# Experts' gate and up products with raw fp32 weight tiles as the stationary operand, and no split of expert weights

## The chip, the cores and the metric

One Trainium2 chip, 8 cores, every core with its own batch entry (512 tokens of 256 features) and a copy of all weights. The metric is the device time of the slowest core in microseconds (us), median of the runs. TensorE is written PE, its weight loads PEld, VectorE DVE, ScalarE ACT, GpSimd POOL, SyncE SP. MB and GB/s are decimal.

## What is computed

The output is x + A(xn) + F(xn), with xn the layer norm of x. A is a linear attention of 32 heads of 64 features (relu on q and k). F is a causal softmax attention of 16 heads of 16 features, followed by a mixture of 8 experts of which each token takes two:

```python
logits = x_flat @ Wr.T
top_logits, top_idx = jax.lax.top_k(logits, 2)
probs = jax.nn.softmax(top_logits, axis=-1)
hg = jnp.einsum('eih,th->eti', Wg, x_flat)     # I = 512, H = 256
hu = jnp.einsum('eih,th->eti', Wu, x_flat)
y = jnp.einsum('ehi,eti->eth', Wd, jax.nn.silu(hg) * hu)
return jnp.einsum('eth,te->th', y, cw)
```

All inputs and outputs are fp32.

## The kernel before, in words

Every engine runs its own list of steps, drawn from one common order (`order()`, with the string `SCHEDULE` written out by hand for the first part and a loop for the expert blocks from block FIRST = 4 on). A step is named by a word and its indices; each engine that takes part in it (`ENGINES`) does its share and then raises its own counter, and other engines wait for that counter (`w.on(engine, step)`). An engine works strictly in the order of its list. Results of TensorE go to a ring of R = 5 PSUM banks; the step that takes bank n waits until the user of n - 5 has been read out.

The first 225 us hold both attentions (the steps k, v, q, kv, o, oT, y of the linear one; S, E, T, AV of the softmax one), interleaved. Then the router picks two experts per token (`logits`, `top`, `rank`). `rank` gives each (token, choice) a place in NB = 15 blocks of 128 rows: blocks 0 to 7 belong to experts 0 to 7, blocks 8 to 14 to the expert that still has tokens over. Eight `scatter` steps on GpSimd write token rows to their places in DRAM (`x_places`), and SP reads the blocks back (`load_places`, L408 to L412).

Per expert block j the steps are:

- `ew` (GpSimd, L463 to L516): one DMA of the block's three weight matrices, 128 partitions of 3072 floats (1.57 MB), into one of RAW = 3 buffers (`SLOT`); blocks 8 and up take an indirect DMA.
- `ws` (L522, L734, L891, L1084): the weights are split. ScalarE writes the rounded part (`hi`, float32r) to `stack[0]` or `Wa[0]`, and GpSimd or VectorE writes `lo = raw - hi` to `stack[1]` or `Wa[1]`. Three steps per block: n = 0 gate (first 768 columns of the subtraction on GpSimd, the last 256 on VectorE), n = 1 up, n = 2 down (the last 256 columns of the copy on VectorE). In the profile qstack and kstack are the two parts of even blocks, Wa_hi and Wa_lo those of odd ones; raw_e, pv and tokens are the three raw buffers.
- `jT` (L706): two 128x128 transposes of the block's token rows; ScalarE writes the rounded part and VectorE the rest (into x2T_hi, x2T_lo).
- `G` and `U`: the token rows are stationary, the weights move, 512 columns; each is `products` (L542 to L549), three float32r products (hi hi, hi lo, lo hi) for each of 2 blocks of the contraction. ScalarE takes silu of G, VectorE multiplies U with it (L1102) into h.
- `hT` (L717): four transposes of h, split like jT into kq_hi and kq_lo.
- `dn`: three products for each of 4 blocks of the contraction, 256 columns; ScalarE scales the result with the token's share into yb (part of raw_a).
- `put` (GpSimd, L531): an indirect DMA adds the rows of yb to the output in DRAM. It waits until the put of the block before has landed.

A raw buffer may be loaded again when the splits of its last block are done:

```python
w.on("pool", ("ws", BEFORE[j], 0))
w.on("dve", ("ws", BEFORE[j], 2))
```

In the loop from block 4 on, the order of one block is G(j), U(j), jT(j+1), ws(j+1, 1), dn(j-1), ws(j+1, 2), hT(j), ew(j+4), ws(j+2, 0), put(j-1). SLOT is 0, 1, 0, 2, 1, 0, 2, 1, ...: block 2 follows block 0 in buffer 0, block 3 is the first in buffer 2 (which holds token data until the scatters are done).

## Time and profile before

| what | value |
|---|---|
| median of 3 runs | 375.85 us (375.15 to 378.93) |
| profiled execution, its own time | 378.94 us |
| its span, slowest core (core 5) | 377.0 us |
| busy of core 5: PE, PEld | 312.4 us (83%), 270.6 us (72%) |
| busy of core 5: DVE, ACT, POOL | 258.4 us (69%), 198.5 us (53%), 125.2 us (33%) |

The span runs from the first to the last instruction of a core. Busy shares are averages over the whole span. All rows below are from core 5 unless another core is named, and their times are counted from the start of that core's span. Matmuls are pipelined: the start times tell how fast they follow each other, the durations overlap.

### The profile page before, as it was taken

The page shows a single profiled execution, that of the slowest core. Times are in us where ns is not written, and L with a number is a line of the kernel's source. Part 1 is how long each engine was busy: PE and PEld are TensorE (multiplying, and loading weights), DVE is VectorE, ACT ScalarE, POOL GpSimd, SP SyncE. Part 2 cuts the span into 40 slices and gives each one's busy share as a digit, 9 for nine tenths or more (in the row PEclk, how much of TensorE's full clock was granted, in tenths as well). Part 3 has the DMA queues.
Part 4 walks back from the last instruction along what each step waited for, and adds up shares of the span by engine and source line. Part 5 has one row for each costly group of instructions (what it writes and reads, how often), then busy time and mean ns, then how long its engine had stood idle before and what let it go on. Part 6 is the DMA issues. An engine that isn't in the chain of part 4 may idle for free.

```text
span 377.0 us, 5808 instructions; the slowest of 8 cores (362.0 to 377.0 us)
## 1 busy us (share of the span) xinstructions
PE 312.4 (83%) x2253; PEld 270.6 (72%) x2253; DVE 258.4 (69%) x517; ACT 198.5 (53%) x385; POOL 125.2 (33%) x116
## 2 busy tenths in 40 slices
PE   0379549999999999999999999779986969778760
PEld 0259437887987888898988999767965757667650
DVE  4236614478786687786568988347598998999930
ACT  3434206487756566755557461235564876766620
POOL 5013200332300150220134401731255766767622
PEclk9878755599999999999999989959999999999986
DMA  7619999627982021130023311741479999998222
GB/s 110 197 69 233 120 118 122 151 83 180 147 134 77 30 84 30 30 83 2 2 56 86 111 58 33 246 90 23 162 250 231 301 273 268 290 250 287 39 28 28
DMA packets 23419, 48.17 MB, mean 128 GB/s; under 512 B 6368, under 2 KB 13536, under 8 KB 21472
## 3 DMA queue, kind: packets, MB, share of 16 engines
q1 hardware_dynamic: 18688, 21.18, 28.3%
q0 software_dynamic: 4704, 26.63, 26.2%
q8 instruction: 18, 0.29, 0.3%
q14 instruction: 9, 0.07, 0.1%
HBM read 40.02 MB, written 7.78 MB: 127 GB/s over the span
## 4 chain that ended last, share of the span: by engine, by line
PE 64%; DVE 14%; DMA 7%; SPq 5%; ACT 4%; POOL 3%; issue 2%; another core or an unknown queue 1%; POOLq 0%; ACTq 0%
PE ring L548 40%; PE scores L646 6%; PE ring L655 5%; DVE kstack L891 4%; DMA kstack<-stack_store 4%; DVE Wa_lo L891 3%; PE ring L611 3%; PE scores L649 3%; PE mixed L669 2%; PE ring L555 2%; SPq L375 2%; DMA raw_r<-wr 2%; PE ring L614 1%; DVE kq_lo L891 1%; POOL Wa_lo L522 1%
## 5 line engine op out<-in xcount | busy, mean ns | idle before, releaser
L482 POOL TENSOR_TENSOR Wa_lo<-raw_a,Wa_hi 128x512 fp32r<-128x512 f32 x32 | 40.9, 1291 | 171.6 <-ACT Wa_hi L734 171.5
L734 ACT ACTIVATE pv<-ring 128x512 f16<-128x512 f32 (+4 forms) x66 | 26.9, 443 | 32.1 <-PE ring L655 27.4
L734 ACT ACTIVATE kq_hi<-ring 128x512 fp32r<-128x512 f32 x47 | 28.1, 599 | 23.5 <-PE ring L548 19.3
L548 PE MATMUL ring<-Wa_hi,xT_hi 128*128 128x256 f32 x128 | 38.0, 297 | 0.7 <-DVE tokens L973 0.7
L548 PE MATMUL ring<-Wa_lo,xT_hi 128*128 128x256 f32 x128 | 36.5, 285 | 0.0
L548 PE MATMUL ring<-Wa_hi,xT_lo 128*128 128x256 f32 x128 | 36.5, 285 | 0.0
L990 DVE TENSOR_REDUCE minus_max<-scores 128x2 f32<-128x1024 f32 (+3 forms) x32 | 26.2, 819 | 14.6 <-PE scores L649 14.3
L531 POOL DMA_INDIRECT out<-raw_a,number_of x15 | 26.3, 1751 | 29.9 <-DMA out<-raw_a,number_of 22.2
L646 PE MATMUL scores<-kstack,qstack 64*128 64x512 f32 (+3 forms) x64 | 28.1, 439 | 8.5 <-DMA kstack<-stack_store 8.1
L734 ACT ACTIVATE sc<-scores,minus_max 128x512 f32<-128x512 f32 (+3 forms) x64 | 30.3, 531 | 8.7 <-DVE minus_max L990 8.6
L994 DVE TENSOR_TENSOR pv<-ring,pv 128x512 f16<-128x512 f32 (+3 forms) x64 | 28.9, 483 | 4.1 <-ACT pv L734 4.0
L611 PE MATMUL ring<-v,kq_hi 128*128 128x260 f32 x64 | 20.3, 377 | 6.8 <-DVE kq_lo L941 6.8
L548 PEld LDWEIGHTS ring<-Wa_hi,xT_hi 128*128 128x128 f32 x128 | 24.9, 195 | 0.9 <-DVE tokens L973 0.9
L655 PE MATMUL ring<-ident,sc 128*128 128x128 f32 x160 | 25.3, 291 | 0.0
L548 PEld LDWEIGHTS ring<-Wa_lo,xT_hi 128*128 128x128 f32 x128 | 24.9, 194 | 0.0
L548 PEld LDWEIGHTS ring<-Wa_hi,xT_lo 128*128 128x128 f32 x128 | 24.8, 194 | 0.0
L646 PEld LDWEIGHTS scores<-kstack,qstack 64*128 64x128 f32 x64 | 12.3, 192 | 15.5 <-DMA kstack<-stack_store 8.4
L734 ACT ACTIVATE Wa_hi<-raw_a 128x512 fp32r<-128x512 f32 x32 | 19.6, 633 | 5.5 <-DMA raw_a<-wa 4.8
L555 PE MATMUL ring<-ident,tokens 128*128 128x128 f32 x88 | 13.5, 290 | 8.9 <-DVE tokens L919 8.5
L548 PE MATMUL ring<-kv_hi,kq_hi 128*128 128x130 f32 x64 | 19.1, 298 | 0.8 <-DVE kv_lo L891 0.8
L548 PE MATMUL ring<-kv_lo,kq_hi 128*128 128x130 f32 x64 | 19.0, 297 | 0.0
L548 PE MATMUL ring<-kv_hi,kq_lo 128*128 128x130 f32 x64 | 19.0, 297 | 0.0
(245 smaller groups left out, 981.9 us busy)
## 6 DMA issues: line engine op xcount, KB each, us to landing
raw_a<-wa SPq DMA_DIRECT2D x32, 256.0 KB, 3.5
raw_e<-we POOLq DMA_DIRECT2D x3, 1536.0 KB
pv<-we POOLq DMA_DIRECT2D x3, 1536.0 KB, 7.8
tokens<-we POOLq DMA_DIRECT2D x2, 1536.0 KB, 7.9
qstack<-stack_store SPq DMA_DIRECT2D x16, 128.0 KB, 13.7
kstack<-stack_store SPq DMA_DIRECT2D x16, 128.0 KB, 14.8
x_places<-zeros SPq DMA_DIRECT2D x1, 1920.0 KB, 16.1
raw_a<-x_places SPq DMA_DIRECT2D x15, 128.0 KB, 4.3
```

The lines of the kernel that those rows point to most:

```text
L482: last = nc.gpsimd.tensor_tensor(chunk_weight(1, c, j).rearrange("p c n -> p (c n)"), raw_a[:, j, :], chunk_weight(0, c, j).rearrange("p c ...
L531: pool.indirect_dma_start(out=out, out_offset=bass.IndirectOffsetOnAxis(ap=number_of[:, j:j + 1], axis=0), in_=yb[:, j % YR], in_offset=No ...
L548: last = nc.tensor.matmul(to, left(a, c), right(b, c), start=n == 0, stop=n == len(pairs) - 1)
L555: last = nc.tensor.transpose(to[:, t * P:(t + 1) * P], src[:, t, c * P:(c + 1) * P], ident[:])
L611: last = nc.tensor.matmul(to[:, 0:4 * VW], left, v_both[:, t, :, heads, :], start=t == 0, stop=t == NT - 1)
L646: nc.tensor.matmul(scores[:, j, 0:(i + 1) * P], qstack[rows, hp, i * P:(i + 1) * P], kstack[rows, hp, 0:(i + 1) * P], start=True, stop=False)
L649: last = nc.tensor.matmul(scores[:, j, i * P:(i + 1) * P], ident_16[:], mask[:], start=False, stop=True)
L655: last = nc.tensor.transpose(to[:, kb * P:(kb + 1) * P], sc[:, slot, j, kb * P:(kb + 1) * P], ident[:])
L734: return nc.scalar.activation(to, src, func, **kw)
L891: return nc.vector.tensor_tensor(to, src, hi.bitcast(F32), ALU.subtract)
L990: last = nc.vector.tensor_reduce(minus_max[:, n % 2, :], scores[:, :, 0:(i + 1) * P], AX.X, ALU.max, negate=True)
L994: last = nc.vector.tensor_tensor(pT[1][:, slot, j, 0:(i + 1) * P], src[:, 0:(i + 1) * P], pT[0][:, slot, j, 0:(i + 1) * P], ALU.subtract)
```

## The change

The expert weights are used as they land, in plain fp32. Gate and up are computed transposed: for each of the IC = 4 slices of 128 intermediate features and each of the DC = 2 slices of the contraction, a 128x128 tile of raw weights is the stationary operand and the transposed tokens jT (128 columns, now one fp32 copy by VectorE, in a ring of TOP = 2 that lies in pv) move. Their product with silu is hT directly, so that hT's transposes and its split go. Down takes the four slices of hT as stationary operand and moves 256 columns of raw weights. All `ws` and `hT` steps go, with `block_weight`, `gate_up`, `down` and `columns`.

```diff
-SLOT = [0, 1] + [(0, 2, 1)[j % 3] for j in range(NB - 2)]
+SLOT = [j % RAW for j in range(NB)]
...
-        "ew": [("ew", j) for j in range(FIRST + 4)],
-        "ws": [("ws", j, n) for j in range(FIRST + 1) for n in range(3)] + [("ws", FIRST + 1, 0)],
+        "ew": [("ew", j) for j in range(FIRST + RAW - 1)],
...
-        more = j + 1 < NB
-        out += [("G", j), ("U", j)] + [("jT", j + 1), ("ws", j + 1, 1)] * more
-        out += [("dn", j - 1)] + [("ws", j + 1, 2)] * more + [("hT", j)] + [("ew", j + 4)] * (j + 4 < NB)
-        out += [("ws", j + 2, 0)] * (j + 2 < NB) + [("put", j - 1)]
+        out += [("G", j), ("U", j)] + [("jT", j + 1)] * (j + 1 < NB)
+        out += [("dn", j - 1)] + [("ew", j + RAW - 1)] * (j + RAW - 1 < NB) + [("put", j - 1)]
...
-                        w.on("pool", ("ws", BEFORE[j], 0))
-                        w.on("dve", ("ws", BEFORE[j], 2))
+                        w.on("pe", ("dn", BEFORE[j]))
...
-                    w.on("pool", ("ws", j, 0))
-                    w.on("dve", ("ws", j, n))
-                    last = products(to, lambda a, c: jT[a][:, j % XR, c, :], lambda b, c: gate_up(b, j, n)[:, c, :], DC)
-                elif kind == "hT":
+                    pe.wait_ge(raw_e_in[SLOT[j]], 16 * USE[j])
+                    weights = raw_weight(j, n, DC)
+                    for i in range(IC):
+                        for c in range(DC):
+                            last = nc.tensor.matmul(to[:, i * P:(i + 1) * P], weights[:, c, i * P:(i + 1) * P], jT[:, j % TOP, c, :],
+                                                    start=c == 0, stop=c == DC - 1)
+                elif kind == "dn":
                     j = s[1]
                     w.on("dve", ("U", j))
+                    weights = raw_weight(j, 2, IC)
                     for c in range(IC):
-                        last = nc.tensor.transpose(to[:, c * P:(c + 1) * P], h[:, j % 2, c * P:(c + 1) * P], ident[:])
-                elif kind == "dn":
-                    j = s[1]
-                    w.on("dve", ("hT", j))
-                    w.on("dve", ("ws", j, 2))
-                    last = products(to[:, 0:D], lambda a, c: hT[a][:, j % NT, c, :], lambda b, c: down(b, j)[:, c, :], IC)
+                        last = nc.tensor.matmul(to[:, 0:D], hT[:, j % 2, c * P:(c + 1) * P], weights[:, c, :],
+                                                start=c == 0, stop=c == IC - 1)
...
-                    last = rest(jT[1][:, j % XR], src[:, 0:D].rearrange("p (c s) -> p c s", c=DC), jT[0][:, j % XR])
+                    w.on("pe", ("U", j - TOP) if j >= TOP else ("AV", *UNITS[-1]))
+                    last = nc.vector.tensor_copy(jT[:, j % TOP], src[:, 0:D].rearrange("p (c s) -> p c s", c=DC))
```

The end of `SCHEDULE` is written anew without `ws` and `hT`:

```diff
-    o o W o AV S o AV T E T kv T T kv AV W AV W W foT q foT kh q oT oT ws W yf yf o rms o o o xm v v k mT mT oT oT
-    ws k logits y rank ew ws y top q ew scatter scatter kv kv q v scatter k scatter kh v scatter k scatter scatter
-    scatter o o W ws o kv o kv ws q q kh oT oT W jT o o o o G jT U oT oT G jT ws hT y y U ew ew places ws ws dn hT
-    ws res ws ws G dn jT jT U ew ws put ws G hT U ew ws dn ws put ew hT ws put
+    kv T T kv AV W AV W W foT q foT kh q oT oT W yf yf o rms o o o xm v v k mT mT oT oT k logits y rank ew y top q
+    scatter scatter kv kv q v scatter k scatter kh v scatter k scatter scatter scatter ew o o W o kv o kv q q kh oT oT
+    W jT o o o o G jT U oT oT G jT y y U places dn ew res G dn ew jT jT U put G U dn ew put put
```

Blocks 0 and 1 are loaded ahead of the scatters, block 2 behind them, block 3 behind dn(0), and each block j + 2 behind dn(j - 1).

## Rows read from the trace of the kernel before

**Rows 1.** View of all cores: span, mean granted clock; the dies' medians.

```profile
core 5: 377.0 us, clock 0.915
...
die 0 (median of its cores): 364.8 us, clock 0.948
die 1 (median of its cores): 373.2 us, clock 0.932
```

**Rows 2.** Windows view, 300 to 340 us: busy of each engine, clock, DMA share, GB/s.

```profile
core 5: us, PE busy (x) PEld busy (x) DVE busy (x) ACT busy (x) POOL busy (x), PEclk, DMA share, GB/s
300.00:340.00 40.00, 30.93 (x179) 25.69 (x178) 36.45 (x42) 27.67 (x42) 27.49 (x18) 1.00 0.98 275
```

**Rows 3.** Groups by line and form, 270 to 377 us: busy us, mean ns.

```profile
L891 DVE TENSOR_TENSOR kstack<-raw_e,qstack 128x1024 fp32r<-128x1024 f32 x6 | 8.4, 1405 | 0.6 <-ACT qstack L734 0.5
...
L1102 DVE TENSOR_TENSOR sc<-ring,sc 128x512 f32<-128x512 f32 x14 | 9.6, 683 | 3.1 <-PE ring L548 3.1
```

**Rows 4.** Timeline of POOL: start us, us, what; issues of weight loads.

```profile
260.43 0.58 POOL L511 DMA_DIRECT2D tokens<-we  x1
...
300.22 1.00 POOL L513 DMA_INDIRECT raw_e<-we,weight_row  x1 [0.59 <-DVE kq_lo L891]
...
313.91 0.99 POOL L513 DMA_INDIRECT pv<-we,weight_row  x1 [0.27 <-issue]
...
340.64 0.97 POOL L513 DMA_INDIRECT raw_e<-we,weight_row  x1 [0.53 <-DVE kq_lo L891]
```

**Rows 5.** Timeline of PE, one block: gate, transposes, down, transposes.

```profile
316.91 0.48 PE L548 MATMUL ring<-qstack,x2T_hi 128*128 128x512 f32 x1 [0.94 <-ACT qstack L734]
...
319.31 0.39 PE L548 MATMUL ring<-kstack,x2T_hi 128*128 128x512 f32 x1
319.55 0.40 PE L548 MATMUL ring<-qstack,x2T_lo 128*128 128x512 f32 x1
...
321.32 0.28 PE L548 MATMUL ring<-Wa_lo,kq_hi 128*128 128x256 f32 x1
321.44 0.28 PE L548 MATMUL ring<-Wa_hi,kq_lo 128*128 128x256 f32 x1
321.56 0.60 PE L717 MATMUL ring<-ident,sc 128*128 128x128 f32 x4
```

**Rows 6.** Timeline of PEld: weight loads where 130 columns move.

```profile
242.02 0.19 PEld L548 LDWEIGHTS ring<-kv_hi,kq_lo 128*128 128x128 f32 x1
242.13 0.19 PEld L548 LDWEIGHTS ring<-kv_hi,kq_hi 128*128 128x128 f32 x1
```

**Rows 7.** Windows view of 1 us each, columns as in rows 2; one load alone.

```profile
263.00:264.00 1.00, 1.00 (x6) 0.81 (x5) 0.21 (x1) 0.76 (x2) 0.00 (x0) 1.00 0.91 205
264.00:265.00 1.00, 1.00 (x10) 0.85 (x9) 0.69 (x2) 0.04 (x1) 0.00 (x0) 1.00 0.93 393
265.00:266.00 1.00, 1.00 (x8) 0.87 (x7) 0.62 (x2) 1.00 (x2) 0.00 (x0) 1.00 1.13 467
266.00:267.00 1.00, 1.00 (x8) 0.82 (x7) 0.88 (x2) 0.26 (x2) 0.00 (x0) 1.00 1.04 442
```

**Rows 8.** Timeline of ACT: the first copy of block 10's weights.

```profile
324.29 1.06 ACT L734 ACTIVATE qstack<-pv 128x1024 fp32r<-128x1024 f32 x1 [0.84 <-DMA pv<-we,weight_row]
```

**Rows 9.** Timeline of PE: the first product of dn(0).

```profile
274.31 0.28 PE L548 MATMUL ring<-qstack,kq_hi 128*128 128x256 f32 x1
```

**Rows 10.** The chain of waits that ended last, its end.

```profile
366.17 0.48 ACT raw_a L734
366.65 0.17 issue
366.82 3.85 DMA out<-raw_a,number_of
...
371.20 1.78 POOLq L155
```

**Rows 11.** Timeline of PE on core 5, then core 0; clock of core 5.

```profile
247.88 0.56 PE L611 MATMUL ring<-v,kq_hi 128*128 128x260 f32 x1 [4.85 <-DVE kq_lo L941]
...
258.54 0.30 PE L548 MATMUL ring<-kv_hi,kq_hi 128*128 128x130 f32 x1 [0.75 <-DVE kv_lo L891]
...
250.98 0.30 PE L548 MATMUL ring<-kv_hi,kq_hi 128*128 128x130 f32 x1 [0.82 <-DVE kv_lo L891]
...
245.00:255.00 10.00, 7.12 (x28) 6.69 (x29) 4.97 (x17) 3.57 (x6) 3.29 (x2) 0.50 0.41 86
```

More of the change, by code:

```diff
@@ L139, in takes_part @@
         return s[2] % 2 == 1
-    if s[0] == "ws":
-        return e in ("act pool dve", "act dve", "act dve")[s[2]].split()
     return e in ENGINES[s[0]].split()
@@ L255, in program, with raw_weight @@
         frec = sb("frec", [P, GH])
-        def block_weight(a, j, n):
-            if j % 2 == 0:
-                return stack[a][:, n * EW:(n + 1) * EW].rearrange("p (c n) -> p c n", c=2)
-            halves = Wa[a][:].rearrange("p (c n) -> p c n", n=EW // 2)
-            return (halves[:, 0:2], halves[:, 2:6:3], halves[:, 6:8])[n]
-        def raw_weight(j, n):
-            return raw_e[SLOT[j]][:, n * EW:(n + 1) * EW].rearrange("p (c n) -> p c n", c=2)
-        def gate_up(a, j, n):
-            return block_weight(a, j, n)
-        def down(a, j):
-            flat = block_weight(a, j, 2).rearrange("p c n -> p (c n)")
-            return flat.rearrange("p (c n) -> p c n", c=IC)
-        def columns(part, start, end):
-            return part.rearrange("p c n -> p (c n)")[:, start:end]
+        def raw_weight(j, n, blocks):
+            return raw_e[SLOT[j]][:, n * EW:(n + 1) * EW].rearrange("p (c n) -> p c n", c=blocks)
         free_a = raw_a[:].rearrange("p a n -> p (a n)")
@@ L516, in _ @@
                     continue
-                elif kind == "ws":
-                    j = s[1]
-                    w.on("act", s)
-                    hi, lo = (columns(block_weight(a, j, 0), 0, POOL_TO) for a in range(2))
-                    last = nc.gpsimd.tensor_tensor(lo, columns(raw_weight(j, 0), 0, POOL_TO), hi.bitcast(F32), ALU.subtract)
                 elif kind == "put":
@@ L757, in step @@
                     last = copy(chunk_weight(0, c, j).rearrange("p c n -> p (c n)"), raw_a[:, j, :])
-                elif kind == "ws":
-                    _, j, n = s
-                    act.wait_ge(raw_e_in[SLOT[j]], 16 * USE[j])
-                    if j == 0:
-                        w.on("pe", ("S", *UNITS[-1]))
-                    elif j == 1:
-                        for piece, c in ((("k", CH - 2), ("v", CH - 2)), (("q", CH - 2), ("k", CH - 1)), (("v", CH - 1), ("q", CH - 1)))[n]:
-                            w.on("pe", (piece, c, 1))
-                    else:
-                        w.on("pe", (("G", "U", "dn")[n], j - 2))
-                    hi, raw = block_weight(0, j, n), raw_weight(j, n)
-                    if n == 2:
-                        hi, raw = columns(hi, 0, ACT_TO), columns(raw, 0, ACT_TO)
-                    last = copy(hi, raw)
                 elif kind == "xT":
@@ L839, in step @@
                     last = copy(expgap, gap, ACT.Exp)
-                elif kind == "jT":
-                    j = s[1]
-                    w.on("pe", ("U", j - XR) if j >= XR else ("logits",))
-                    last = copy(jT[0][:, j % XR], src[:, 0:D].rearrange("p (c s) -> p c s", c=DC))
                 elif kind == "G":
@@ L1077, in step @@
                     last = nc.vector.tensor_copy(place[:], place_f[:])
-                elif kind == "ws":
-                    _, j, n = s
-                    hi, lo, raw = block_weight(0, j, n), block_weight(1, j, n), raw_weight(j, n)
-                    if n == 0:
-                        hi, lo, raw = (columns(part, POOL_TO, EW) for part in (hi, lo, raw))
-                    elif n == 2:
-                        link(nc.vector.tensor_copy(columns(hi, ACT_TO, EW), columns(raw, ACT_TO, EW)))
-                    last = rest(lo, raw, hi)
                 elif kind == "places":
@@ L1100, in step @@
                     if j >= 2:
[L1101 to L1105 removed]
+                        w.on("pe", ("dn", j - 2))
+                    last = nc.vector.tensor_tensor(hT[:, j % 2, :], src, silu[:, j % 2, :], ALU.mult)
                 last.then_inc(progress["dve"], 1)
```

36 lines of the change are left out of this document (10 added, 26 removed).

## The prediction

> **What bounds the kernel now.** I read the view of all cores first [rows 1]: cores 4 to 7 take some 8 us longer than cores 0 to 3, so the slowest core (377.0 us) carries something that a whole die shares. The change touches only the last stage, from about 262 us (the first expert block's gate product) to the end, so I went there next. In the window from 300 to 340 us [rows 2] VectorE is busy 36.5 of 40 us, TensorE 30.9, ScalarE 27.7, GpSimd 27.5, and the DMA engines are at a share of 0.98 with 275 GB/s. Two resources are near their limit at once, VectorE and the DMAs. The groups of that stage [rows 3] show why VectorE is: each block's weights (128 x 3072 floats) are split into a rounded part and a rest, with a 128x1024 subtraction of 1.4 us on average for most of it, besides 0.68 us for the gated product. The issues of the weight loads on GpSimd's timeline [rows 4] give the period: block 8's load is issued at 300.22, block 14's at 340.64, six periods, 6.74 us each. TensorE's own work in one is about 4.9 us, and it waits for splits, 0.94 us ahead of one block's gate [rows 5].
>
> **What TensorE does per block, before and after.** In [rows 5] a product with 512 moving columns starts 0.24 us after the one before, one with 256 columns 0.12 us. Twelve of the first (gate, up), twelve of the second (down), six transposes of 0.11 us: 2.8 + 1.4 + 0.65 = 4.9 us.
> After, gate and up are 8 plain fp32 products each, 128 stationary and 128 moving columns, down is 4 products with 256 moving columns, and there are 2 transposes; the 4 of h go. No row shows a plain fp32 product, so I bound one.
> - From below: if it cost one pass, as the split products do, it would be bound by its weight load. Loads follow each other every 0.11 us where only 130 columns move [rows 6]; take 0.115. Block: 16 x 0.115 + 4 x 0.12 + 0.22 = 2.5 us.
> - From above: four passes (two halves of each operand), each with its own load: 4 x 0.115 = 0.46 us. Block: 16 x 0.46 + 4 x 0.47 + 0.22 = 9.5 us.
> - What I take: both halves of the weights are loaded once, and the moving columns pass four times. Two loads are 0.23 us; four passes of 128 columns, at half of the 0.12 us of 256 [rows 5], are 0.23 us too and lie beside them. Down: 4 passes x 0.12 = 0.47 us. P = 16 x 0.23 + 4 x 0.47 + 0.22 = 5.8 us per block.
> The Trainium skill (FP8 and Floating Point Precision, TensorE Precision Notes) has true fp32 as four passes through the array, the high and low halves in all pairs. By that rule a block is one of the last two cases, never the first; the trace of before can't say which, as it has none.
>
> **What goes.** All weight splits: on VectorE two thirds of its work per block (left: the copy of jT, 0.4, and the gated product, 0.7), on ScalarE three copies, on GpSimd the first part's subtraction, and both operations of hT. After that these three engines can't bound: GpSimd keeps one weight issue (1.0 us) and one put (1.6 us) per period. TensorE's waits for splits go, and with them the second bound of now. Between 205 and 256 us the splits of blocks 0 and 1 lie beside a TensorE that works without a gap but for one stall (below): worth nothing.
>
> **What is late next: the load of block j+2.** Before, a buffer was free when its weights were split, about a block ahead of the products. After, it is free when the down product of its block ended, and the load of block j+2 is issued then. With three buffers: load j+2 is issued at the end of dn(j-1), that is P after G(j) starts; it has to land by G(j+2). So two periods hold P and one load L: T = (P + L)/2, or P if that is longer, or the DMA's own time per block.
> L I read twice. Alone: issued at 260.43 [rows 4], the bytes move from 263.2 to 267.2 at 393 to 467 GB/s [rows 7]; with 1.57 MB that is 2.7 us ahead and 4.1 us of transfer, L = 6.8. In the full stage: issued at 313.91 [rows 4], ScalarE begins on it at 324.29, having waited for exactly that DMA [rows 8]: L = 10.4, at 275 GB/s for every core. In the new stage a core has little more than one load in flight and asks for 1.83 MB per period (weights, gathered rows, put): at T = 7.1 that is 258 GB/s, between the two states. I take L = 8.4, so T = (5.8 + 8.4)/2 = 7.1 us, against 6.74. The period gets longer by 0.36 us although TensorE's waits for splits go.
> The Trainium skill (DMA: Bandwidth & Descriptors, on what a DMA's time is made of) gives one software-issued DMA about 2.0 us plus its bytes at 436 GB/s: an estimate of 5.6 us, with the issue 6.2. The lone load's row comes near to it, the loaded one doesn't; by that rule T would be 6.0 and the time 366 us, which is the first rival below, priced there from rows.
>
> **The sum, on core 5's clock.** Until G(0) nothing changes. Block 2's load waits now for the scattered rows (issued about 246.5, landed by 254, needed at 277: no cost); before it was issued at 233. dn(0) started at 274.31 [rows 9]. After: four gate/up halves cost 16 x 0.23/2 = 1.84 instead of 1.4 us each, one hT (0.44) goes: 274.3 + 1.8 - 0.4 = 275.7, dn(0) ends at 277.5. Block 3's load is issued there (before: 270.56, when its buffer had long been split) and lands at 284.5, with L = 7 as the stage is still empty. TensorE is done with G(2), dn(1), two jT and U(2) at 283.5, so it waits 1 us; U(3), dn(2) end at 290. G(4) 290, G(5) waits for the load issued at 290: 297.3; G(6) at 303.5. Then periods of 7.1: G(14) at 303.5 + 8 x 7.1 = 360.3. G, U, dn(13) take 5.7 us, dn(14) ends at 367.8; before it ended at 366.1.
> The tail goes by puts: put(13) is issued at 366.5, put(14) can't be before the other landed, 4.6 us later, and from put(13)'s issue to the end are 10.2 us, as before [rows 10]. End: 376.7, against 377.0. The profiled execution took 378.94 us, so 378.6 after; the median of the runs shown is 375.85, 0.8% below it, and I carry the difference over: 375.5, rounded 376 us. The gain of the tail (no splits behind the last load) is eaten by slower periods ahead of it.
>
> **A stall that may go.** TensorE of core 5 stands still for 4.85 us before 247.88, and all cores of die 1 have such a gap, none of die 0 [rows 11]; from 245 to 255 us the granted clock is 0.5 (1.2 GHz). The same product starts at 258.54 on core 5 and at 250.98 on core 0. Nothing that the profile shows releases it. It falls in a time when block 2's load (issued at 233) and the eight scatters are under way, and the change moves that load. If the gap goes, 7.5 us go with it: 368. I don't count it, for want of a cause.
>
> **Rivals.**
> - Faster: with no second load in flight and gaps on every core, loads land as the lone one did, L = 6.8, T = 6.3. G(14) comes 8 x 0.8 = 6.4 us earlier, 369 us. For it: [rows 7]; against it: bytes per block are the same, and all cores still ask for them. The stall's end gives the same number; both together 362. Chance of either: 0.27.
> - Slower: a plain fp32 product costs more than two loads. Place: TensorE in every block. Each 0.01 us per product adds 0.16 to P and 0.08 to T; from 0.36 us on (P = 7.9) TensorE alone sets the period. At 0.33: P = 7.4, T = 7.9, 385 us. At 0.46: 14 blocks of 9.5 us behind each other from U(1)'s end, 283, dn(14) ends at 409, and with 6.5 us of put 415, on the scale of the median 414. For it: no row shows how loads and passes overlap when one product has several. Chance: 0.15 for each of the two.
> - The DMAs are the bound anyway and the order hides nothing: then T is 1.83 MB at 275 to 300 GB/s = 6.1 to 6.7 us, and the time 367 to 372. It is covered by the first rival's range.
>
> **How the numbers follow.** The forecast has 0.35, its own range 371 to 381; the faster rivals 0.27, the slower ones 0.30; 0.08 is for what I don't see. About 1% is what can be told from no change. Faster by over 1% (under 372): 0.27 and a bit of the forecast and the rest, 0.33. Slower by over 1% (over 379.6): 0.30 and the upper end of the forecast, 0.39. Within: 0.28. The range reaches from both faster rivals together, 362, to past the first of the slow ones, 396; the 0.46 case is left out.
>
> **What would show it.** Right: products of plain fp32 0.23 us apart; in each period from block 5 on TensorE waits about 1.3 us for the DMA of the weights; VectorE busy under 2 us per block; landing 8 to 9 us after issue; DMA share under 0.95. Wrong: no DMA wait at all on TensorE (then P is the bound, slower rival), landing near 7 us (faster rival), or dn(0) not near 275.7 us plus or minus the stall of die 1.

## The result, and the profile after

The changed kernel takes 404.53 us (median of 10 runs, 402.87 to 407.6), the kernel before 377.75 us beside it (10 runs, 375.15 to 383.15). The ratio is 1.0715, with a 95% interval from 1.0648 to 1.0782: slower by 7%. 376 us with a range up to 396 was forecast. The profiled execution took 406.24 us. In some runs of every kernel here the cores of one die get a lower clock and the run takes some per cent longer; where such runs pull a median in the experiments, the lowest runs are named beside it.

The view of all cores after, the three lines that answer to [rows 1]:

```profile
core 6: 404.5 us, clock 0.911
...
die 0 (median of its cores): 398.1 us, clock 0.917
die 1 (median of its cores): 396.9 us, clock 0.912
```

Both dies got slower, and their old difference of 8 us is gone. The windows view of the slowest core, with the columns of [rows 2], from the last stage:

```profile
300.00:340.00 40.00, 29.52 (x183) 27.49 (x181) 4.78 (x9) 4.75 (x9) 11.70 (x10) 0.86 0.66 190
340.00:380.00 40.00, 32.94 (x209) 31.35 (x210) 5.11 (x10) 4.88 (x9) 11.85 (x9) 0.84 0.70 218
```

VectorE fell from 36.45 to 4.78 us, ScalarE from 27.67 to 4.75: what the change removes is removed. But no engine is near a limit now. From 300 to 340 us TensorE is idle for a quarter of the time, the DMA share fell from 0.98 to 0.66, and the granted clock from 1.00 to 0.86. In such a stage something waits for something else most of the time. TensorE's timeline shows what (start us, us, what, and in brackets the idle time ahead and its releaser). Each plain fp32 product is recorded as two instructions, so x32 is the 16 products of a block's gate and up, x16 those of one of them, and x8 the four of a down product; block 4's x32 starts at 302.31:

```profile
273.86 1.89 PE L686 MATMUL ring<-raw_e,sc 128*128 128x256 f32 x8
...
292.18 0.69 PE L671 MATMUL ring<-ident,raw_a 128*128 128x128 f32 x2 [12.70 <-DMA raw_a<-x_places]
292.66 3.62 PE L679 MATMUL ring<-pv,tokens 128*128 128x128 f32 x16
...
302.31 3.73 PE L679 MATMUL ring<-pv 128*128 128x128 f32 x32
305.88 0.38 PE L671 MATMUL ring<-ident,raw_a 128*128 128x128 f32 x2
306.10 1.89 PE L686 MATMUL ring<-raw_e,sc 128*128 128x256 f32 x8
310.66 5.44 PE L679 MATMUL ring<-pv,tokens 128*128 128x128 f32 x32 [2.67 <-DMA tokens<-we]
...
322.71 6.68 PE L679 MATMUL ring<-pv,raw_e 128*128 128x128 f32 x32 [4.67 <-DMA raw_e<-we]
...
331.18 3.73 PE L679 MATMUL ring<-pv 128*128 128x128 f32 x32
...
341.71 5.75 PE L679 MATMUL ring<-pv,tokens 128*128 128x128 f32 x32 [4.86 <-DMA tokens<-we,weight_row]
...
349.25 3.73 PE L679 MATMUL ring<-pv,raw_e 128*128 128x128 f32 x32
...
358.16 5.44 PE L679 MATMUL ring<-pv 128*128 128x128 f32 x32 [3.23 <-DMA pv<-we,weight_row]
...
365.38 3.73 PE L679 MATMUL ring<-pv,tokens 128*128 128x128 f32 x32
...
373.18 5.40 PE L679 MATMUL ring<-pv,raw_e 128*128 128x128 f32 x32 [2.12 <-DMA raw_e<-we,weight_row]
...
380.37 3.73 PE L679 MATMUL ring<-pv 128*128 128x128 f32 x32
...
388.17 3.81 PE L679 MATMUL ring<-pv,tokens 128*128 128x128 f32 x32 [2.12 <-DMA tokens<-we,weight_row]
```

Three things are to be seen. Ahead of jT(4), at 292.18, TensorE waits 12.70 us for the token rows, not for weights. From block 6 on, the wait for weights comes in a lump at every second block, and the block between has none. (This is core 6. Other cores show the lumps too, but some of them wait at several blocks in a row.) And behind most lumps the same 32 instructions take 5.4 to 6.7 us, where 3.73 us is their time at a granted clock of 1.00 (2.4 GHz). The windows view (columns as in [rows 2]) has the clock at 0.50 (1.2 GHz) in the 4 us behind the wait ahead of G(6), and at 1.00 in G(7), which had no wait:

```profile
322.70:324.70 2.00, 1.99 (x9) 2.00 (x10) 0.00 (x0) 0.00 (x0) 0.27 (x1) 0.50 1.02 401
324.70:326.70 2.00, 2.00 (x12) 2.00 (x11) 0.00 (x0) 0.20 (x1) 1.31 (x1) 0.50 0.91 355
...
331.20:334.70 3.50, 3.50 (x33) 3.50 (x32) 0.00 (x0) 1.07 (x2) 2.57 (x2) 1.00 0.57 126
```

GpSimd's timeline, which issues loads (L482, L484) and puts (L496), tells why:

```profile
276.05 0.57 POOL L482 DMA_DIRECT2D raw_e<-we  x1 [17.13 <-PE ring L686]
276.63 2.37 POOL L503 TENSOR_TENSOR acc<-acc,xn 128x1024 f32<-128x1024 f32 x1
279.57 0.55 POOL L482 DMA_DIRECT2D pv<-we  x1 [0.57 <-PE ring L671]
292.56 1.67 POOL L496 DMA_INDIRECT out<-raw_a,number_of  x1 [12.45 <-DMA out<-acc]
...
312.34 1.58 POOL L496 DMA_INDIRECT out<-raw_a,number_of  x1 [7.10 <-DMA out<-raw_a,number_of]
313.35 1.18 POOL L482 DMA_DIRECT2D raw_e<-we  x1
...
331.62 0.99 POOL L484 DMA_INDIRECT tokens<-we,weight_row  x1 [5.60 <-PE ring L686]
...
349.69 0.98 POOL L484 DMA_INDIRECT pv<-we,weight_row  x1 [4.78 <-PE ring L686]
...
365.82 0.98 POOL L484 DMA_INDIRECT raw_e<-we,weight_row  x1 [4.27 <-PE ring L686]
...
380.81 0.98 POOL L484 DMA_INDIRECT tokens<-we,weight_row  x1 [4.74 <-PE ring L686]
```

and SyncE's queue:

```profile
279.03 0.39 SPq L393 DMA_DIRECT2D out<-acc  x1
279.46 56.02 SPq L384 DMA_DIRECT2D raw_a<-x_places  x9
```

The chain of waits that ended last has the landing of that store:

```profile
279.03 12.73 DMA out<-acc
```

`res` (L503), the sum that the output starts from, stands behind block 3's load in GpSimd's list, and that load waits for dn(0). So the store of the sum (`out<-acc`) is issued at 279.03, beside two weight loads (276.05, 279.57), and lands 12.7 us later. The rows of block 4 are issued right behind it on SyncE, and TensorE gets them at 292.18. Put(0) waits for the store too (12.45 us). Later, block 6's load leaves GpSimd at 313.35 although dn(3), which frees its buffer, ended near 307.9: GpSimd stood at a put that waited for the one before (7.10 us).

### The profile page after: what moved, and what is told of

Its sections match the earlier page's. It is cut to its first block, busy times and chain, and to the rows that moved or that the text cites. A ratio compares the mean times of both kernels' runs of the same rounds, so it can differ in the third digit from the quotient of the medians.

```text
span 404.5 us, 6007 instructions; the slowest of 8 cores (392.7 to 404.5 us)
## 1 busy us (share of the span) xinstructions
PE 324.2 (80%) x2433; PEld 291.5 (72%) x2433; DVE 183.5 (45%) x442; ACT 146.1 (36%) x310; POOL 93.7 (23%) x101
## 4 chain that ended last, share of the span: by engine, by line
PE 54%; DMA 24%; issue 8%; SPq 6%; POOL 3%; DVE 1%; ACT 1%; POOLq 0%; another core or an unknown queue 0%; ACTq 0%
PE ring L513 30%; DMA out<-raw_a,number_of 10%; DMA raw_a<-wa 5%; PE scores L611 5%; PE ring L679 4%; PE ring L620 4%; SPq L347 4%; DMA out<-acc 3%; PE ring L576 3%; PE scores L614 2%; PE ring L520 2%; PE mixed L634 2%; DMA tokens<-we,weight_row 2%; DMA raw_e<-we,weight_row 2%; DMA raw_r<-wr 2%
## 5 line engine op out<-in xcount | busy, mean ns | idle before, releaser
L1031 DVE TENSOR_TENSOR sc<-ring,sc 128x512 f32<-128x512 f32 x15 | 10.4, 690 | 85.8 <-PE ring L679 85.8
L496 POOL DMA_INDIRECT out<-raw_a,number_of x15 | 23.8, 1585 | 52.2 <-DMA out<-raw_a,number_of 34.7
L611 PE MATMUL scores<-kstack,qstack 64*128 64x512 f32 (+3 forms) x64 | 26.9, 420 | 9.5 <-DMA kstack<-stack_store 9.1
L699 ACT ACTIVATE sc<-ring 128x512 f32<-128x512 f32 x15 | 9.0, 597 | 66.4 <-PE ring L679 65.1
L926 DVE TENSOR_REDUCE minus_max<-scores 128x2 f32<-128x1024 f32 (+3 forms) x32 | 26.2, 818 | 14.5 <-PE scores L614 14.2
L679 PE MATMUL ring<-pv,tokens 128*128 128x128 f32 x160 | 24.3, 322 | 9.7 <-DMA tokens<-we,weight_row 7.0
L679 PEld LDWEIGHTS ring<-pv,tokens 128*128 128x128 f32 x160 | 23.7, 237 | 10.9 <-issue 10.8
L679 PE MATMUL ring<-pv,raw_e 128*128 128x128 f32 x160 | 24.4, 323 | 6.8 <-DMA raw_e<-we 4.7
L679 PEld LDWEIGHTS ring<-pv,raw_e 128*128 128x128 f32 x160 | 23.9, 239 | 7.6 <-issue 7.5
L699 ACT ACTIVATE kq_hi<-ring 128x512 fp32r<-128x512 f32 x32 | 19.2, 601 | 23.2 <-PE ring L513 22.7
L699 ACT ACTIVATE raw_a<-ring,share_of 128x256 f32<-128x256 f32 x15 | 7.1, 474 | 51.7 <-PE ring L686 48.5
## 6 DMA issues: line engine op xcount, KB each, us to landing
kstack<-stack_store SPq DMA_DIRECT2D x16, 128.0 KB, 12.7
```

The lines of the kernel that those rows point to most:

```text
L496: pool.indirect_dma_start(out=out, out_offset=bass.IndirectOffsetOnAxis(ap=number_of[:, j:j + 1], axis=0), in_=yb[:, j % YR], in_offset=No ...
L611: nc.tensor.matmul(scores[:, j, 0:(i + 1) * P], qstack[rows, hp, i * P:(i + 1) * P], kstack[rows, hp, 0:(i + 1) * P], start=True, stop=False)
L679: last = nc.tensor.matmul(to[:, i * P:(i + 1) * P], weights[:, c, i * P:(i + 1) * P], jT[:, j % TOP, c, :], start=c == 0, stop=c == DC - 1)
L699: return nc.scalar.activation(to, src, func, **kw)
L926: last = nc.vector.tensor_reduce(minus_max[:, n % 2, :], scores[:, :, 0:(i + 1) * P], AX.X, ALU.max, negate=True)
L1031: last = nc.vector.tensor_tensor(hT[:, j % 2, :], src, silu[:, j % 2, :], ALU.mult)
```

## The experiments

Runs of one group ran on one chip and share their runs of the kernel before.

**Group 1 (before: 382.06 us, 7 runs).** e1 moves `res` ahead of block 3's load, nothing else:

```diff
-    W jT o o o o G jT U oT oT G jT y y U places dn ew res G dn ew jT jT U put G U dn ew put put
+    W jT o o o o G jT U oT oT G jT y y U places res dn ew G dn ew jT jT U put G U dn ew put put
```

> Changed kernel with the step res (the sum that SP's base store waits for) moved ahead of block 3's weight load in the common order, so ahead of it in GpSimd's list. Theory A (the stall of jT(4)): in the changed kernel res stood behind a load that waits for dn(0), so base store and the rows of block 4 queued behind two weight loads; now TensorE's wait of 12.7 us ahead of jT(4) falls under 2 us and the time falls by 9 to 12 us, to 393 to 396. Rival (the loads of blocks 3 and 4 land no earlier than that anyway): the wait only moves from jT(4) to G(3), the time falls by under 4 us.

Measured: 400.14 us (397.81 to 400.69, 4 runs). TensorE of its slowest core:

```profile
283.27 0.44 PE L671 MATMUL ring<-ident,raw_a 128*128 128x128 f32 x2 [2.73 <-DMA raw_a<-x_places]
...
289.80 6.29 PE L679 MATMUL ring<-pv,raw_e 128*128 128x128 f32 x32 [4.30 <-DMA raw_e<-we]
```

The store, now issued ahead of both loads, landed in 3.8 us instead of 12.7, and the wait ahead of jT(4) fell from 12.70 to 2.73 us, as the store's place says. But G(3) now waits 4.30 us for weights issued at 277.12 and used at 289.80: 12.7 us for a load that shares the DMAs with a second load and the rows. The 12.70 us had covered the late load of block 3. So the store's place is worth about 4 us on the traces' clock (G(5) starts at 306.38 us, in the changed kernel at 310.66; in the mean of the eight cores at 302.3 instead of 307.5), not the 9 to 12 us of theory A; its rival said under 4.

e2 puts `put` ahead of `ew` in GpSimd's order:

```diff
-        out += [("dn", j - 1)] + [("ew", j + RAW - 1)] * (j + RAW - 1 < NB) + [("put", j - 1)]
+        out += [("dn", j - 1), ("put", j - 1)] + [("ew", j + RAW - 1)] * (j + RAW - 1 < NB)
```

> Changed kernel with put(j-1) ahead of the weight load of block j+2 in the loop from block 4 on. Theory B (the put chain): a weight load's issue stands behind a put that waits for the landing of the put before, 8 us because that put goes behind a weight load; with the put first it lands in 4 to 5 us and blocks nobody, the load is issued 2.1 us after the end of dn: time from G(5) to G(14) falls from 77.5 to 70 to 74 us, the time by 3 to 7 us. Rival C (period = (P + L)/2 with no part of the puts): every load is issued 2.1 us later, the period grows by 1 us, the time by 9 us.

Measured: 427.18 us (426.18 to 437.09, 4 runs). Both forecasts missed: it is some 22 us slower than the changed kernel. A load now leaves 2.84 us after its buffer is free, instead of 0.44. From G(6) to G(14) the stage takes 79.7 us (327.00 to 406.66), 19.9 a pair of blocks, where the changed kernel takes 65.5 (16.4 a pair). 2.4 us more of issue became 3.5 us more per pair; the loads of blocks 8, 10, 12 and 14 also took 9.4 us from issue to use in the mean, where the changed kernel's took 8.3. With three buffers every microsecond ahead of a load's issue is on the path.

e3 takes out the puts of blocks 0 to 13, whose rows then miss the experts' share:

```diff
+                    if j < NB - 1:
+                        continue
                     w.on("act", ("dn", j))
```

> Changed kernel without the puts of blocks 0 to 13 (the output lacks their rows; only the last put is issued, and ScalarE's and SP's waits for the others go). Theory B: without the chain of puts the period of blocks 5 to 14 falls from 8.6 to 7.1 to 7.4 us, as (P + L)/2 has it, the time by 11 to 14 us plus 4 us at the tail, to 386 to 390. Rival C (the loads alone set 8.6, because they land late in the contention of eight cores): the period stays over 8.2, the time falls by the tail only, 4 to 6 us. Under both the wait ahead of jT(4) stays near 12 us.

Measured: 396.75 us (395.7 to 399.82, 4 runs). The wait ahead of jT(4) is still 12.73 us; from G(5) to G(14) it is 68.6 us (312.25 to 380.88), against 77.5, or 7.6 us a block: between what theory B (7.1 to 7.4) and rival C (over 8.2) said. The puts cost some 9 us of the slowest core's stage, and 8 us in the mean of the eight cores (73.6 and 65.9 us), by their waits or by their bytes.

e4 gives the weights five buffers instead of three (the two more lie where qstack and kstack were, which are free after the last scores), so that block j + 4 is loaded when dn(j - 1) ended; blocks 2 and 3 are now loaded ahead of the scatters, like block 1:

```diff
-RAW = 3
+RAW = 5
```

> Changed kernel with five weight buffers instead of three (two in the space of qstack and kstack, free after the last scores), blocks 1 to 3 loaded from 210 us on. Theory D (depth: the load of a block is asked for one period ahead only): TensorE waits for no weights, products follow each other, the period is TensorE's 5.8 or the DMA's 6.1 to 6.7 us, the time falls to 372 to 380. Theory B alone: the order of load and put is as it was, each put still lands 8 us after a load, so the period stays 8 and the time falls by under 8 us. The wait ahead of jT(4) stays or grows under both, as its cause is untouched.

Measured: 391.53 us (389.17 to 395.31, 4 runs). Its windows view, and the last issues on GpSimd:

```profile
300.00:340.00 40.00, 40.00 (x309) 38.56 (x308) 7.33 (x14) 8.02 (x15) 14.01 (x11) 1.00 0.72 211
```

```profile
373.06 1.55 POOL L500 DMA_INDIRECT out<-raw_a,number_of  x1 [3.02 <-DMA out<-raw_a,number_of]
377.51 1.55 POOL L500 DMA_INDIRECT out<-raw_a,number_of  x1 [2.89 <-DMA out<-raw_a,number_of]
381.86 1.55 POOL L500 DMA_INDIRECT out<-raw_a,number_of  x1 [2.81 <-DMA out<-raw_a,number_of]
```

TensorE is busy for all 40 us at a clock of 1.00 and takes 5.52 us a block: with more buffers the waits and the clock's fall go together, as theory D has it. It is done near 370, but the puts, each behind the landing of the one before, end only at 387. A new bound took over, which theory D had left out; its 372 to 380 us was missed by 12 us. The jT(4) wait (11.83 us) stayed.

**Group 2 (before: 376.43 us, 7 runs).** f0 is the changed kernel again: 406.31 us (404.44 to 423.38, 5 runs; the lowest three 404.44, 405.8 and 406.31).

> The changed kernel as it is, for comparison on the chip of this group: 1.07 of the kernel before, about 403 to 409 us where before is at 378 to 382.

f1 puts together five buffers, `put` ahead of `ew`, `res` ahead of the loads, and the rows of blocks 4 and 5 read ahead of the store:

```diff
+            for j in range(XR, XR + 2):
+                load_places(j)
             w.on("pool", ("res",))
             sp.dma_start(rows(out[0:S]), acc[:]).then_inc(base_stored, 16)
```

> Five weight buffers; res ahead of the load behind dn(0); the rows of blocks 4 and 5 fetched ahead of the base store; block 4's weights loaded behind the last W of GpSimd, not right behind the scatters; put ahead of the weight load in every block. If depth, the stall of jT(4) and the put chain are the whole story: TensorE's expert part is 15 blocks of 5.5 us with no wait over 1 us, the last put lands about 7 us behind the last down product, the time is 362 to 370 us, faster than both kernels. If the put chain is bound by its landing (over 5.5 us each under load) it ends later than TensorE by more than 12 us, 372 to 378 us.

Block 4's load also moves, behind GpSimd's last `W`. Measured: 376.33 us (372.94 to 379.53, 4 runs), level with the kernel before. No jT waits any more. Its windows view:

```profile
300.00:340.00 40.00, 34.59 (x244) 32.09 (x244) 6.13 (x12) 6.24 (x12) 15.45 (x12) 0.96 1.00 283
```

The DMA share is 1.00, and GpSimd alternates put and load: from put(0) at 279.82 to put(14) at 365.65 each takes 6.1 us. Which of the two bounds it is open here; groups 3 and 4 take it up.

f2 keeps TensorE busy: 12 more products, whose result nobody reads, ahead of the wait for weights in blocks 6, 8, ..., 14.

```diff
+                    if n == 0 and j >= 6 and j % 2 == 0:
+                        for _ in range(12):
+                            nc.tensor.matmul(to[:, 0:P], jT[:, j % TOP, 0, :], jT[:, j % TOP, 1, :], start=True, stop=True)
                     pe.wait_ge(raw_e_in[SLOT[j]], 16 * USE[j])
```

> Changed kernel with 12 products of 128 columns (2.7 us, their result overwritten) in front of TensorE's wait for the weights of blocks 6, 8, 10, 12 and 14. Theory E (the lumped wait of 5 us every second block lowers the granted clock, and the block after it takes 7.5 us instead of 5.8): the work fills a wait that is there anyway, the clock stays at 1.0, each such block is 1.6 us shorter, the time falls by 4 to 8 us. Rival (the clock costs nothing since the next load is what counts): no change, within 2 us; or slower by up to 2.7 us per block on cores that did not wait there.

Measured: 413.88 us (402.16 to 420.45, 6 runs; the lowest two 402.16 and 402.3). The clock from 300 to 340 us is 0.95 (f0: 0.87), and in the profiled execution (402.16 us) G(5) to G(14) takes 72.3 us (311.96 to 384.23) instead of f0's 75.8. The two lowest runs are 3.6 us under the middle of f0's lowest three, which agrees with these 3.5 us. It is under 1%, of two runs, and so no more than a hint that the clock's fall costs the kernel that much. It can cost more: ahead of G(10) and G(14) no wait for weights is left behind the unused products, so there they may themselves have held TensorE.

f3 loads only the first third of each block's weights and uses it for all three products:

```diff
-            return raw_e[SLOT[j]][:, n * EW:(n + 1) * EW]
+            return raw_e[SLOT[j]][:, 0:EW]
```

> Changed kernel that loads only the first third of each block's weights (4 KB of 12 KB per partition) and uses it for gate, up and down alike, so up and down leave out their own weights. Theory C (a load's time is on the path): L falls from 8 to 10 us to 4 to 5, under TensorE's 5.8, so its waits for weights go and blocks 5 to 14 take 5.5 to 6 us each instead of 8.6: the time falls by 25 to 32 us counted with the shorter wait of jT(4). Rival (TensorE's own products or the puts set the 8.6): less than 12 us.

Up and down then leave out their own weights. Measured: 372.65 us (369.74 to 385.19, 4 runs), 34 us under f0. Windows view:

```profile
300.00:340.00 40.00, 38.58 (x291) 36.12 (x290) 7.15 (x14) 7.03 (x13) 18.82 (x15) 1.00 0.63 134
```

With short loads, three buffers are enough: no wait over 1.42 us from block 5 on, clock 1.00. So the loads' bytes are at the root of the slow stage. f3 doesn't divide them further: with a third of the bytes the store and the rows of block 4 land sooner too (the wait ahead of jT(4) is 4.12 us), and the puts wait less.

**Group 3 (before: 379.9 us, 7 runs).** Why does a put take up to 9.7 us to land here, and not the 3.85 of [rows 10]? g1 is the changed kernel with the loads of blocks 3 to 7 issued by SyncE, in another queue:

```diff
+            def load_block(j):
+                if j in SP_LOADS:
+                    w.on("pe", ("dn", BEFORE[j]))
+                    sp.dma_start(raw_e[SLOT[j]], we[j * P:(j + 1) * P]).then_inc(raw_e_sp[SLOT[j]], 16)
```

> The changed kernel, but the loads of blocks 3 to 7 are issued by SyncE, each when the down product before it ended; GpSimd keeps the puts and the indexed loads of blocks 8 to 14. Theory A (a put that lands in 8 to 10 us is slow because it stands behind a weight load in GpSimd's one software queue): puts 0 to 4 land in about 4 us after their issue, GpSimd is never late with a load, and jT(4) waits 0 to 3 us as the base store is no longer behind a load; G(5) starts 7 to 9 us earlier than in the changed kernel (near 302), the pairs up to block 8 shrink by a put's lateness (1 to 2 us), the time is 394 to 398 us. Theory B (DMAs share their rings evenly, so who issues does not matter): puts still land in 7 to 9 us while a weight load moves, only the jT(4) wait goes, and the weight waits behind it grow as in the first experiment: 400 to 403 us.

Measured: 396.69 us (395.31 to 397.67, 4 runs). GpSimd:

```profile
284.16 1.62 POOL L509 DMA_INDIRECT out<-raw_a,number_of  x1 [4.81 <-ACT raw_a L712]
297.77 1.58 POOL L509 DMA_INDIRECT out<-raw_a,number_of  x1 [11.98 <-DMA out<-raw_a,number_of]
307.93 1.56 POOL L509 DMA_INDIRECT out<-raw_a,number_of  x1 [8.59 <-DMA out<-raw_a,number_of]
314.72 1.55 POOL L509 DMA_INDIRECT out<-raw_a,number_of  x1 [5.22 <-DMA out<-raw_a,number_of]
```

Put(0), alone in its queue, has landed 13.6 us after its issue, the next after 10.2 and 6.8 us, beside loads issued at 280.36, 283.25, 298.73, 304.25 and 312.57 by SyncE. Theory A (a place in one queue) falls: a put is slow whenever weight loads move, whoever issues them. The time came out in A's range for another reason. The jT(4) wait is nearly gone (2.06 us), the loads of blocks 3 to 7 no longer stand behind a waiting put, and G(5) to G(14) is 71.9 us (306.79 to 378.71). Block 6's load is issued at 304.25, and G(6) starts at 312.58, 5.79 us behind G(5), where the changed kernel took 12.05: that one delay was the late issue.

g2 does the same in f1, for blocks 5 to 7:

> The kernel with five weight buffers, puts ahead of loads and early rows (f1), and in addition the loads of blocks 5 to 7 issued by SyncE. Theory A (the software queue holds the puts back): TensorE ends near 340 as before, puts 0 to 3 are out earlier, and the put chain ends 4 to 8 us sooner than 365.7: 368 to 372 us on the median. Theory B (the DMAs are at a share of 1.00 and are the bound whoever issues): no difference from f1, 375 to 378 us.

Measured: 377.66 us (376.59 to 380.57, 6 runs), no gain over f1, as theory B has it; theory A (the software queue) falls here too. That the DMAs' bytes are f1's bound, theory B's reason, isn't shown by it. On core 0 put(1) leaves 15.0 us behind put(0), the others 4.4 to 6.6 us behind the one before.

g3 is f1 without the puts of blocks 0 to 13, whose rows miss the experts' share:

> The kernel with five weight buffers (f1) without the puts of blocks 0 to 13; only block 14 is added to the output, so the rows of the other blocks miss the experts' share. If the put chain is what ends f1, TensorE and its last down product end at 336 to 341 us, one put of 4 us and the end follow, and the time is 348 to 353 us. If the DMAs' bytes bound f1 (weights 1.57 MB and rows 0.13 MB a block at 283 GB/s: 6.0 us a block, against 6.5 with puts) the last load lands only 3 to 5 us earlier than in f1, and the same number comes out less by that: 344 to 349 us. Above 360 us would say that neither holds and the wait lies ahead of the expert blocks.

Measured: 358.26 us (357.52 to 359.86, 4 runs). Two windows, and TensorE's last product:

```profile
280.00:300.00 20.00, 20.00 (x159) 19.38 (x158) 4.18 (x8) 3.69 (x7) 3.04 (x4) 1.00 0.97 329
...
320.00:340.00 20.00, 20.00 (x156) 19.30 (x155) 3.06 (x6) 4.29 (x8) 1.87 (x2) 1.00 0.67 218
```

```profile
347.95 1.89 PE L691 MATMUL ring<-tokens,sc 128*128 128x256 f32 x8
```

The forecast missed by 5 us: TensorE itself, 5.52 us a block without a gap, ends at 349.8, not at 341. Without puts TensorE is the bound, and the DMAs carry up to 329 GB/s: the 275 to 283 GB/s of the kernel before and of f1 are no ceiling. The puts are worth 18 us of f1's time (15 us by the two profiled spans, 371.2 and 355.8), more than the 14 x 0.13 MB they carry would take at that rate (6 us).

**Group 4 (before: 378.29 us, 17 runs; h3 and h4, on another chip: 379.37 us, 11 runs).** Is it the chain of waits? In h1 (five buffers) and h2 (the changed kernel) the puts of blocks 1, 3, 5, 7 and 9 are added to a second array, so that a put waits only for the one two blocks back; one DMA adds that array to the output ahead of put(11):

```diff
+SIDE = (1, 3, 5, 7, 9)
+MERGE = 11
...
+                    if j == MERGE:
+                        pool.wait_ge(put, 16 * (earlier - 1))
+                        pool.wait_ge(put_b, 16 * len(SIDE))
+                        pool.dma_start(out[0:S], more[0:S], accum_op=ALU.add, max_dma_last_dim=4 * D).then_inc(put, 16)
```

> The kernel with five weight buffers (f1), but the puts go in two chains: blocks 1, 3, 5, 7, 9 are added to a second array in DRAM, the others to the output, and one DMA adds the second array to the output ahead of put(11). A put then waits for the put two blocks back. If the put chain on GpSimd is what holds f1 (14 steps of 6.1 us from put(0) at 279.8 to put(14) at 365.7), the loads are issued as dn ends and the DMAs' bytes are next: about 6.2 us a block from G(5), near 288, so the last down product ends near 350, and the end is some 10 us later (a chain of one or two puts): 362 to 368 us, below the kernel before. If the DMAs' bytes were the bound of f1 all along (share 1.00), nothing is gained and the merge costs 3 to 5 us: 376 to 381 us.

> The changed kernel with three weight buffers and nothing else altered than the puts in two chains, as in h1. The run without puts gave 9 us less than the changed kernel. If that was the wait for the put before (which delays weight issues behind it on GpSimd by up to 7 us), this gets 5 to 8 us of it: 396 to 401 us. If it was the puts' bytes and descriptors on the DMAs, the time stays at 404 to 409 us, with the merge's cost on top.

Measured: h1 372.92 us (371.62 to 407.11, 13 runs), ratio to before 0.9907 (0.9845 to 0.9968); h2 408.25 us (406.29 to 409.04, 5 runs), ratio 1.0842 (1.0763 to 1.0921). h1 lies between its two forecasts, h2 in its second. In h1 TensorE is busy from 280 to 340 us almost without a gap; the end is a row of puts again, this time behind the merge. In h2 G(5) to G(14) took 69.7 us instead of f0's 75.8, but the merge, issued at 375.33, held the next put until 385.52. The place of the merge spoils both. h3 and h4 give all odd blocks to the second array and merge behind put(14):

```diff
-SIDE = (1, 3, 5, 7, 9)
-MERGE = 11
+SIDE = (1, 3, 5, 7, 9, 11, 13)
+MERGE = NB
```

> As h1 (five weight buffers, two chains of puts), but all odd blocks go to the second array, and the merge is the last DMA, behind put(14), where no weight load is in flight. In h1 the merge waited 7.9 us, landed in 6.1 us, and four puts of 4.4 us stood in a row behind it while TensorE had ended at 352.8. If it is this queue of puts that ends h1, the end is now at: last down product 352, put(14) 4.5 us, merge 4 to 6 us, so a span of 362 to 365 and a median of 365 to 368 us. If the wait moved into the puts themselves (each slow while loads move), put(13) and put(14) are late too and the time stays at 371 to 374 us.

> The changed kernel (three buffers) with two chains of puts and the merge at the end. In h2 the distance from G(5) to G(14) fell from 75.8 to 69.7 us, and the misplaced merge (9.6 us to land, then four puts) took it back. If that reading holds, G(5) to G(14) is 69 to 71 us again, the last down product ends near 391, and put(14) and the merge end it at 400 at the latest: 396 to 401 us. If the put's wait was no cost, G(5) to G(14) is 74 to 76 us and the time 406 us or more.

Measured: h3 368.84 us (366.75 to 384.17, 6 runs), 2.8% under the kernel before by the medians; five of its six runs lie at 371.3 us or less, and the lowest of the 11 beside it at 377.7. Its windows view and GpSimd's last issues:

```profile
300.00:340.00 40.00, 38.74 (x290) 36.16 (x289) 7.16 (x14) 7.50 (x14) 16.53 (x14) 1.00 1.03 299
```

```profile
350.68 1.56 POOL L512 DMA_INDIRECT more<-raw_a,number_of  x1 [3.41 <-ACT raw_a L719]
352.51 1.56 POOL L512 DMA_INDIRECT out<-raw_a,number_of  x1 [0.27 <-issue]
356.64 1.15 POOL L517 DMA_DIRECT2D out<-more  x1 [2.58 <-DMA out<-raw_a,number_of]
```

With five buffers the put chain was the bound of f1: the bytes are all there (share 1.03, 299 GB/s), yet put(14) leaves 13 us earlier than in f1. So the plain fp32 form with five buffers, early rows and two chains is faster than the kernel before. How much of that the arithmetic gives isn't shown: the split form was not run with two chains of puts or early rows.

h4: 415.14 us (406.69 to 429.24, 5 runs). Profiled at 406.69 us:

```profile
311.38 6.59 PE L693 MATMUL ring<-pv,tokens 128*128 128x128 f32 x32 [3.41 <-DMA tokens<-we]
...
383.63 3.81 PE L693 MATMUL ring<-pv,tokens 128*128 128x128 f32 x32 [1.99 <-DMA tokens<-we,weight_row]
```

From G(5) to G(14) it is 72.3 us, between the two forecasts; in f0 it is 75.8, in h2 69.7. The put waits cost the three-buffer kernel 3 to 6 us of the stage, and the merge, issued at 396.97 with the end at 404.9, takes more than that. The total shows no gain: the two lowest runs, 406.69 and 408.11, are no lower than f0's lowest three. The means of the eight cores divide what e3 saved: G(5) to G(14) takes 73.8 us in f0, 69.4 in h4 and 65.9 in e3. So some 4 us are the waits of one put for the other, and all of it lies between G(5) and G(6) (12.0 us in f0, 7.5 in h4), where block 6's load was late. The other 3.5 us go only with the puts themselves; whether it is their bytes isn't shown.

## Why the prediction was wrong

By its own steps, against core 6 of the profile after:

- **The fp32 product: right.** 16 products take 3.57 us from start to start of what follows (302.31 to 305.88, 0.223 us each, 0.23 taken); down is 0.43 us each (0.47 taken). A block at clock 1.00 is 5.5 us, 5.8 taken. The slower rival (a product above 0.36 us) didn't happen. By the prediction's own formula TensorE alone sets the period only once P is over L = 8.4, a product of 0.39 us, and its 409 us at 0.46 is 13 blocks and two down products, not 14 blocks; neither slip touches the forecast. The trace fits the rule that was weighed (the Trainium skill, FP8 and Floating Point Precision, TensorE Precision Notes, four passes): 256 columns at 0.12 us a pass would be 0.48 us, and 0.43 is nearer to that than to two passes.
- **What goes: right.** VectorE is busy 4.78 us in 40, about 1.0 us per block; 1.1 was taken.
- **Until dn(0): right within 2 us.** 273.86 against 275.7. The stall of die 1 stayed (3.5 us on cores 4, 6 and 7) although block 2's load had moved, so it wasn't that load's. And block 2's load, costed at nothing, seems to cost something: it now moves beside the rows of block 0, and all cores of die 0 wait 4.4 to 6.4 us for these rows ahead of jT(0), where they waited under 1 us before. That fits the dies having drawn level, but no run tests it; the slowest core was not hit.
- **From dn(0) to G(5): failed, +13.4 us** (310.66 against 297.3). The step "TensorE is done with G(2), dn(1), two jT and U(2) at 283.5, so it waits 1 us" followed only the weights. The move of block 3's load behind dn(0) also moves `res` behind it, and with it the store of the sum, block 4's rows and put(0). These DMAs were in the schedule's text and were not counted. e1 shows their own share, about 4 us. What is left in e1 is 9.1 us (306.38 against 297.3): G(3) starts 5.3 us late (289.80 against 284.5), because a load beside a second one took 12.7 us where "L = 7 as the stage is still empty" was taken; the block behind it, partly at half clock, takes 7.9 us instead of 5.5; and block 5's load takes 8.7 us instead of 7.3.
- **The period T = (P + L)/2: the form fits, the term P mis-sized, +8.7 us.** L of blocks 8, 10, 12, 14, from the issue in GpSimd's rows to the product in TensorE's, is 10.1, 8.5, 7.4 and 7.4 us: 8.3 in the mean, 8.4 taken; they differ so much that the close mean is partly luck. But the wait comes whole at every second block, where 1.3 us at each was expected, and the block behind it runs its gate and up at half clock for a part: 7.6 us in the mean (341.71 to 349.25 is one), where P = 5.8 was put in. With 0.44 us from the product's end to the issue, a pair is 7.6 + 0.4 + 8.3 = 16.4 us, and four pairs from G(6) to G(14) are 65.5 us: what is measured, against 4 x 14.2. P was taken as a constant though it depends on the wait. That is the sum of the slowest core: on the other seven G(6) to G(14) takes 59.1 to 64.1 us, so part of the 8.7 us is that the time is that of the slowest of eight cores. f2 lifted the clock and won only 3.5 us on the way; whether the full 1.8 us per pair could be had is open.
- **"These three engines can't bound: GpSimd keeps one weight issue (1.0 us) and one put (1.6 us) per period": failed, +5.9 us.** That is 12.05 us from G(5) to G(6), where 6.2 was taken. It counted GpSimd's busy time, not its waits. Each put waits for the one before, which takes 4.5 us alone but 6.0 to 9.7 beside a load, and the load behind it in the list starts late: block 6's by 5.5 us. In g1 and h4, where it isn't late, the delay is gone or smaller. Before the change loads were issued a block ahead, and the same waits were free. e2 shows the price when every load stands behind a put.
- **The tail: right.** 10.0 us from put(13)'s issue to the end, 10.2 taken.

13.4 + 5.9 + 8.7 = 28.0 us, and the span is 27.8 over the one forecast. The slowdown was missed because the slower rivals looked only at TensorE's own price: none was a store that moves with a load, a low clock behind a wait, or a wait in GpSimd's list. The faster rivals rested on the lone load's 6.8 us: the four loads read above took 7.4 us or more.

## What to carry to other kernels

When a buffer comes free only after the last product instead of after a copy, count what that does to the issue of the next load, and every instruction in the issuing engine's list that now stands behind it: here a moved load dragged a store and a row load with it, and 7% was lost although VectorE's busy time in 40 us fell by seven eighths. Price a load by the state it will meet (one beside a second took 12.7 us), and a block behind a wait by the clock that it gets. If the staging copy goes, add buffers at the same time, and look for the next chain: here it was puts that wait for each other, and only with that one split did the kernel come out under the one before.

## What the runs showed of the hardware

- A small transfer beside large ones is slow in any queue: a 128-row put took 3.8 to 4.6 us alone, and 13.6, 10.2 and 6.8 us beside weight loads issued on another engine (g1); the 0.5 MB store took 12.7 us between two loads on core 6 (5.5 to 13.2 us on the eight cores), and 3.1 to 4.1 us ahead of them in e1.
- The DMA share says little of what more can be moved: a share of 0.97 came with 329 GB/s (g3, 280 to 300 us), 0.98 with 275 GB/s before, 1.00 with 283 GB/s in f1.
- One 1.57 MB weight load took 6.8 us alone [rows 4, rows 7], 12.7 us from issue to use beside a second one (e1), and 15.2 us from issue to landing with five buffers in h3 (312.41 to 327.58), where it held TensorE for only 1.01 us.
- Behind waits of 2.1 to 4.9 us for weights the next 32 instructions took 5.4 to 6.7 us instead of 3.73, with a granted clock of 0.50 (1.2 GHz) in the first 4 us behind the one ahead of G(6); behind the 2.12 us ahead of G(14) they took 3.81. The length of the wait alone doesn't decide it: behind 3.04 us in e1 they took 3.81, behind 1.91 us in e3 5.44.
- A product of 128x128 by 128 columns in plain fp32 takes 0.223 us, twice the 0.11 us spacing of weight loads in [rows 6] and as much as four passes of 128 columns at half of the 0.12 us of [rows 5]: the runs don't tell which of the two sets it. With 256 columns it takes 0.43 us, more than the two weight loads that the trace records for a product, so there the columns set it.
